# Four graph layers on eight cores: a multiply-and-add mask, VectorE's z for two tiles, and the witness moved

## What was changed

GpSimd makes the mask from `code` by a multiplication and an addition. VectorE makes z of layer 2's first two tiles (tile 0 in halves, then tile 1 whole); GpSimd begins at tile 2, after VectorE's. ScalarE's relu of tile 0 goes in halves, and the copy of `wh`'s second pair moves behind it. At layer 1's end the degrees and updates of the first four tiles go in pairs, and GpSimd adds their result to x. The witness passes of tiles 4 to 7, the reduction of their words and the row check move into layer 3's loop. TensorE runs 12 and then 3 dummy products at the start instead of 8, and 14 instead of 12 at layer 1's end.

```diff
+Z0_PARTS = ((0, 4), (4, 8))
@@ order_of
-    order += seen[0:2] + pool0[2:] + [("empty",) + p3] + seen[2:5] + pool1
+    order += seen[0:2] + pool0[2:] + [("empty",) + p3] + seen[2:4] + pool1
...
-    order += [("degree", 0, 4), ("update", 0, 4), ("degree", 4, 8), ("leaky", 0, 4), ("x_add", 0, 4)]
+    order += [("degree", 0, 2), ("update", 0, 2), ("degree", 2, 4), ("update", 2, 4), ("leaky", 0, 4), ("x_add", 0, 4),
+              ("degree", 4, 8)]
...
-    order += [("warm", 12, (1, 6, 8), OUT), ("stats", 2) + g0, ("rstd", 2) + g0, ("warm", 8, (2,) + g0, OUT)]
+    order += [("warm", 14, (1, 6, 8), OUT), ("stats", 2) + g0, ("rstd", 2) + g0, ("warm", 8, (2,) + g0, OUT)]
...
-    order += [("empty",) + t1, ("empty",) + t2, seen[5], ("empty",) + s0, ("fill",) + s2, ("fill",) + s1]
-    order += [("fill",) + w0, ("fill",) + w1, ("empty",) + s2, ("empty",) + s1, ("empty",) + w0, ("empty",) + w1]
+    order += [("empty",) + t1, ("empty",) + t2, ("empty",) + s0, ("fill",) + s2, ("fill",) + s1]
+    order += [("fill",) + w0, ("fill",) + w1, ("empty",) + s2, ("empty",) + s1, ("empty",) + w0]
...
-    beside = {(0, "A"): [("fill",) + w2, ("fill",) + w3, ("empty",) + w2, ("empty",) + w3, seen[6]],
+    beside = {(0, "A"): [("fill",) + w2, ("fill",) + w3, ("empty",) + w1, ("empty",) + w2, ("empty",) + w3],
...
-              (9, "D"): [("stats", 3) + g1, ("rstd", 3) + g1] + norm(3, *g0) + [seen[7]],
-              (10, "A"): [("witness_words",) if not all_types else ("none",)],
+              (9, "D"): [("stats", 3) + g1, ("rstd", 3) + g1] + norm(3, *g0),
...
-    beside = {(0, "A"): [("witness_rows",)], (2, "A"): [("witness_count",)], (4, "A"): [("witness_redo",)]}
+    beside = {(0, "A"): seen[4:6], (1, "A"): [seen[6]], (2, "A"): [seen[7]], (3, "A"): [("witness_words",)],
+              (4, "A"): [("witness_rows",)], (6, "A"): [("witness_count",)], (8, "A"): [("witness_redo",)]}
@@ GpSimd
+                        elif ev == ("x_add", 0, 4):
+                            pool.wait_ge(pooled, 1)
+                            nc.gpsimd.tensor_tensor(xs[:, 0:4, :], xs[:, 0:4, :], upd[:, 0:4, :], ALU.add
+                                                    ).then_inc(pool_added, 1)
...
-                            nc.gpsimd.tensor_scalar(minus[:, r, :], code[:, r, :], 0.0, MASKED, ALU.is_equal, ALU.mult
+                            nc.gpsimd.tensor_scalar(minus[:, r, :], code[:, r, :], -MASKED, MASKED, ALU.mult, ALU.add
...
-                        elif ev[0] == "front0" and ev[1] == 2 and ev[2] >= 1:
+                        elif ev[0] == "front0" and ev[1] == 2 and ev[2] >= 2:
                             _, _, t, g = ev
+                            if t == 2:
+                                wait_emptied(pool, rows_of("s_j", 2, 0, R))
+                                pool.wait_ge(minus_done, R)
+                                pool.wait_ge(z0_ready, len(Z0_PARTS) + 1)
@@ TensorE
-                        warm(8, out_ps)
+                        warm(12, out_ps)
+                        pe.wait_ge(x_in[1], 16)
+                        warm(3, out_ps)
@@ ScalarE
-                            nc.scalar.activation(pair(t), z[:, g % Z, :], ACT.Relu, bias=whv[:, t, D:D + 1], scale=4.0
-                                                 ).then_inc(relu2, 1)
+                            for b, e in Z0_PARTS if t == 0 else ((0, R),):
+                                ks = slice(b * P, e * P)
+                                if t == 0:
+                                    act.wait_ge(z0_ready, e * len(Z0_PARTS) // R)
+                                nc.scalar.activation(pair(t)[:, ks], z[:, g % Z, ks], ACT.Relu,
+                                                     bias=whv[:, t, D:D + 1], scale=4.0).then_inc(relu2, 1)
@@ VectorE
+                            elif (layer, b) == (2, 0):
+                                dve.wait_ge(pool_added, 1)
...
-                                for hf in range(2):
-                                    ks = slice(hf * HALF, (hf + 1) * HALF)
-                                    wait_emptied(dve, rows_of("s_j", 2, 4 * hf, 4 * hf + 4))
+                                for b, e in Z0_PARTS:
+                                    ks = slice(b * P, e * P)
+                                    wait_emptied(dve, rows_of("s_j", 2, b, e))
                                     nc.vector.tensor_tensor(z[:, g % Z, ks], s_j[:, ks], minus[:, t, ks], ALU.add
                                                             ).then_inc(z0_ready, 1)
+                                nc.vector.tensor_tensor(z[:, (g + 1) % Z, :], s_j[:, :], minus[:, t + 1, :], ALU.add
+                                                        ).then_inc(z0_ready, 1)
```

More of the change, by code:

```diff
@@ L301, in one_pass @@
             split_vals = [ev[1:] for ev in order if ev[0] == "split_val"]
+            degrees = [ev[1:] for ev in order if ev[0] == "degree"]
             rstds = [ev[1:] for ev in order if ev[0] == "rstd"]
@@ L332, in one_pass @@
             mean_done = sem(tag + "mean_done")
+            pool_added = sem(tag + "pool_added")
             own_done = sem(tag + "own_done")
@@ L526, in _ @@
                                                     ).then_inc(wb_step, 1)
-                        elif ev[0] == "front0" and ev[1] == 2 and ev[2] >= 1:
+                        elif ev[0] == "front0" and ev[1] == 2 and ev[2] >= 2:
                             _, _, t, g = ev
+                            if t == 2:
+                                wait_emptied(pool, rows_of("s_j", 2, 0, R))
+                                pool.wait_ge(minus_done, R)
+                                pool.wait_ge(z0_ready, len(Z0_PARTS) + 1)
                             pool.wait_ge(probs_ready, g - Z + 1)
[L531 to L537, removed]
+                            nc.gpsimd.tensor_tensor(z[:, g % Z, :], s_j[:, :], minus[:, t, :], ALU.add
+                                                    ).then_inc(z_ready, 1)
                         elif ev[0] == "relu" and ev[2] not in MASKED_ON_PE:
@@ L814, in _ @@
                             _, b, e = ev
-                            act.wait_ge(degree_done, e // 4)
+                            act.wait_ge(degree_done, degrees.index((b, e)) + 1)
                             for j in range(b, e):
@@ L872, in _ @@
                             _, _, t, g = ev
-                            act.wait_ge(*((z_ready, t + 1) if t else (z0_ready, 2)))
-                            if t == 0:
+                            if t >= 2:
+                                act.wait_ge(z_ready, t - 1)
+                            elif t == 1:
+                                wait_emptied(act, before(ev))
+                                act.wait_ge(z0_ready, len(Z0_PARTS) + 1)
+                            else:
                                 wait_emptied(act, before(ev))
@@ L1049, in _ @@
                             ins.then_inc(degree_done, 1)
-                            dve.wait_ge(degree_done, e // 4)
+                            dve.wait_ge(degree_done, degrees.index((b, e)) + 1)
                         elif ev[0] == "update":
@@ L1066, in _ @@
                             _, b, e = ev
+                            if b == 0:
+                                continue
                             dve.wait_ge(pooled, e // 4)
@@ L1114, in _ @@
                                 dve.wait_ge(minus_done, R)
-                                dve.wait_ge(probs_ready, g - Z + 1)
-                                for hf in range(2):
-                                    ks = slice(hf * HALF, (hf + 1) * HALF)
-                                    wait_emptied(dve, rows_of("s_j", 2, 4 * hf, 4 * hf + 4))
+                                dve.wait_ge(probs_ready, g + 1 - Z + 1)
+                                for b, e in Z0_PARTS:
+                                    ks = slice(b * P, e * P)
+                                    wait_emptied(dve, rows_of("s_j", 2, b, e))
                                     nc.vector.tensor_tensor(z[:, g % Z, ks], s_j[:, ks], minus[:, t, ks], ALU.add
                                                             ).then_inc(z0_ready, 1)
+                                nc.vector.tensor_tensor(z[:, (g + 1) % Z, :], s_j[:, :], minus[:, t + 1, :], ALU.add
+                                                        ).then_inc(z0_ready, 1)
                         elif ev[0] == "front1" and ev[1] == 2:
                             _, _, t, g = ev
-                            dve.wait_ge(relu2, t + 1)
+                            dve.wait_ge(relu2, t + len(Z0_PARTS))
                             settled(nc.vector.tensor_tensor_reduce(z[:, g % Z, :], z[:, g % Z, :], pair(t), 0.2, LOWEST,
                                                                    ALU.add, ALU.max, row_max[:, t:t + 1]))
-                            negated(g, row_max[:, t:t + 1], ALU.mult, -1024.0, 1.0 / 1024)
```

(2 more changed lines are left out.)

## What the kernel has to compute

```python
h = relu(layernorm(x)); x = x + L0(h, adj)
h = relu(layernorm(x)); x = x + L1(h, adj)
h = relu(layernorm(x)); x = x + L2(h, adj)
h = relu(layernorm(x)); x = x + L3(h, adj)

# L1: mean over neighbours
mask = (adj != 0); counts = mask.sum(axis=1)
pooled = einsum('boi,bod->bid', mask, nodes) / maximum(counts, 1)   # 0 where counts == 0
out = leaky_relu(nodes @ B + pooled @ W, 0.1)

# L2: attention from two vectors
Wh = h @ W;  s_i = Wh @ a_src;  s_j = Wh @ a_dst
e = leaky_relu(s_i[:, :, None] + s_j[:, None, :], 0.2)
out = softmax(where(adj == 0, -inf, e)) @ Wh

# L0 and L3: attention whose score form is picked by adj's value (8 and 4 forms)
```

## Baseline

| what | before |
|---|---|
| device time, median of 3 runs | 168.04 us (167.79 to 168.15) |
| the profiled execution's own time | 168.3 us |
| span of its slowest core (core 7) | 166.2 us |
| TensorE, VectorE, ScalarE, GpSimd busy | 83%, 77%, 63%, 53% |
| granted TensorE clock, 0 to 20 us | 0.83 |
| granted TensorE clock, 88 to 99 us | 0.96 |
| granted TensorE clock, 99 to 117.8 us | 0.84 |
| TensorE idle before layer 2's first transposes (96.86 us) | 4.06 us |
| TensorE idle before the dummy products at 81.02, before the transposes at 84.61 | 1.34 us, 1.54 us |
| `minus` on GpSimd, one tile | 3.66 us, 8 of them |

### Its profile

One profiled execution on the slowest core, in us unless ns is written; L12 is line 12 of the kernel. 1 busy time (PEld: TensorE's weight loads), 2 busy tenths in 40 slices (PEclk: granted clock), 3 DMA queues, 4 the chain that ended last, 5 costly groups with the idle time before them and its releaser, 6 DMA issues.

```text
span 166.2 us, 3480 instructions; the slowest of 8 cores (163.4 to 166.2 us)
## 1 busy us (share of the span) xinstructions
PE 137.3 (83%) x1255; PEld 111.2 (67%) x1255; DVE 127.7 (77%) x354; ACT 104.1 (63%) x198; POOL 88.1 (53%) x79
## 2 busy tenths in 40 slices
PE   6279899899979899799669349999999889997930
PEld 6255456477647688699558239999994467776830
DVE  1755788998898996699969974798997688889610
ACT  3235478883767676512084699697577898879500
POOL 1594581999997022992637978500349075650000
PEclk9965999999999999999999985899999999999996
DMA  5759990000000000000000000000000000002110
GB/s 129 163 106 120 154 160 11 0 0 4 2 0 0 4 0 4 4 4 0 0 0 4 0 0 0 0 4 0 4 0 4 0 0 0 4 0 63 34 34 8
DMA packets 3747, 4.25 MB, mean 26 GB/s; under 512 B 272, under 2 KB 2448, under 8 KB 3728
## 3 DMA queue, kind: packets, MB, share of 16 engines
q0 software_dynamic: 1152, 2.10, 8.6%
q1 hardware_dynamic: 2576, 1.90, 4.6%
HBM read 5.57 MB, written 0.52 MB: 37 GB/s over the span
## 4 chain that ended last, share of the span: by engine, by line
PE 57%; DVE 17%; ACT 8%; issue 7%; DMA 3%; POOL 2%; SPq 0%; ACTq 0%; DVEq 0%; POOLq 0%
PE turned L737 10%; PE out_ps L756 8%; PE scores L425 7%; PE scores L427 6%; PE scores L426 6%; DMA xs<-in_x 3%; PE out_ps L425 2%; PE scores L666 2%; PE out_ps L427 2%; PE out_ps L426 2%; DVE seen_words L1190 2%; PE scores L668 2%; DVE scores L1093 2%; POOL rstd L473 2%; DVE pT L1166 2%
## 5 line engine op out<-in xcount | busy, mean ns | idle before, releaser
L737 PE MATMUL turned<-ident,probs 128*128 128x128 f32 x192 | 26.6, 284 | 7.1 <-ACT probs L893 6.0
L511 POOL TENSOR_SCALAR minus<-code 128x1024 bf16<-128x1024 f16 x8 | 29.2, 3656 | 0.7
L893 ACT ACTIVATE probs<-z,exp_bias 128x1024 f32<-128x1024 f32 x24 | 27.6, 1151 | 2.6 <-DVE exp_bias L930 2.5
L737 PEld LDWEIGHTS turned<-ident,probs 128*128 128x128 f32 x192 | 22.5, 147 | 9.9 <-ACT probs L893 9.1
L473 POOL TENSOR_TENSOR rstd<-var_eps,minus_half 128x2 f32<-128x2 f32 (+1 forms) x11 | 10.3, 937 | 28.4 <-DVE minus_mean L985 28.4
L1166 DVE TENSOR_TENSOR pT<-turned,pT 128x512 f16<-128x512 f32 x32 | 20.5, 683 | 4.2 <-ACT pT L909 4.1
L909 ACT ACTIVATE pT<-turned 128x512 f16<-128x512 f32 x32 | 17.4, 598 | 5.0 <-PE turned L737 5.0
L425 PE MATMUL out_ps<-val_hi,pT 128*128 128x128 f16 x112 | 19.5, 219 | 0.5 <-DVE xs L1180 0.5
L427 PE MATMUL out_ps<-val_hi,pT 128*128 128x128 f16 x112 | 19.5, 219 | 0.0
L426 PE MATMUL out_ps<-val_lo,pT 128*128 128x128 f16 x112 | 19.5, 219 | 0.0
L536 POOL TENSOR_TENSOR z<-s_j,minus 128x1024 f32<-128x1024 f32 (+1 forms) x8 | 16.3, 2053 | 5.1 <-issue 3.2
(11 more groups left out here) (240 smaller groups left out, 356.1 us busy)
## 6 DMA issues: line engine op xcount, KB each, us to landing
code<-in_adj POOLq DMA_DIRECT2D x8, 256.0 KB, 9.6
xs<-in_x SPq DMA_DIRECT2D x2, 256.0 KB, 4.2
w_later<-in_later SPq DMA_DIRECT2D x1, 384.0 KB, 8.2
w_early<-in_early SPq DMA_DIRECT2D x1, 256.0 KB, 6.4
out_x<-xs SPq DMA_DIRECT2D x1, 256.0 KB, 2.3
w_early<-in_early SPq DMA_DIRECT2D x1, 195.5 KB, 7.5
out_x<-xs SPq DMA_DIRECT2D x1, 128.0 KB, 3.5
out_x<-xs SPq DMA_DIRECT2D x2, 64.0 KB, 1.6
```

Of the source, the lines that this page charges most:

```text
L511: nc.gpsimd.tensor_scalar(minus[:, r, :], code[:, r, :], 0.0, MASKED, ALU.is_equal, ALU.mult).then_inc(minus_done, 1)
L737: mm = nc.tensor.transpose(turned[:, hf, j * P:(j + 1) * P], probs[:, g % 2, c * P:(c + 1) * P], ident[:, :])
L893: nc.scalar.activation(probs[:, g % 2, :], z[:, g % Z, :], ACT.Exp, bias=exp_bias[:, g % 2:g % 2 + 1], accum_out=row_sum[:, g % 4:g % 4 + ...
```

## A guess before measuring

Where the change acts, chains from engine to engine, not busy time, set the end. Gains of 2.8 (layer 2's head), 1.2 (layer 1's end), 1.7 (clock) and 0.6 (start), less 1.7 (layer 3), give 4.6: 163.4 us, range 160.6 to 166.2.

## Measured

Run time went down by 2.7%.

The changed kernel takes 163.02 us (median of 4 runs, 162.72 to 164.04) against 167.91 us before: a ratio of 0.9729, with a 95% interval of 0.9686 to 0.9773. The profiled execution took 163.01 us, and its slowest core (core 5) spans 160.8 us. An execution that was slowed at a lower granted clock on some of its cores is left out of every median, such as the 166.74 us of the kernel with tile 1's z alone put back on GpSimd.

The account below looks back on a forecast made before the run.

Parts of the forecast that it names:

- The head of layer 2: Layer 2's head: without witness passes and GpSimd beside VectorE's z, first row maximum 3.0 us earlier, about 2.8 counted.
- The clock behind the pause: Layer 2's slow-clock stretch, up to 2.7 us: mostly goes as TensorE's pause shrinks to about 1.2 us; chance 0.65, counted 1.7.
- The start: Kernel's start: more dummy products may lift a slow clock at 8 to 16 us, 0.6 us in the mean.
- Layer 1's end: Layer 1's end: addition leaves VectorE, pairs let it and the leaky step run under the last products, 1.2 us earlier.
- Layer 3: Layer 3's head: three witness passes (2.07 us) before the first row maximum; with fourth pass and word reduction, 1.7 us lost.
- The mask: GpSimd's mask: the cheaper form, if it is cheaper on GpSimd, lies off the path.

## Review

### Why the prediction was right, and which of its terms were mis-sized

The forecast was 163.4 us, and the kernel took 163.02. The main cause of the 4.9 us is that two stretches in which TensorE stood idle and then worked at a low clock became shorter or went away. One is the head of layer 2, net of what the moved witness costs: with GpSimd's z (layer 2's masked scores) and the witness passes (VectorE's side work on the edge codes) put back the kernel took 166.19 us, 3.17 more. Of these, 0.9 us lie behind the last addition, unexplained. The other is the start: with the old eight dummy products the kernel took 165.81 us, 2.79 more. These two do not add up to the gain: the time is that of the slowest core, the low stretches fall on different cores in different kernels, and the runs that undo a part overlap.

**The head of layer 2: right, a little larger.** The forecast said that layer 2's first row maximum would come 3.0 us earlier, 2.8 of it kept. The stage before it fell from 13.15 to 9.92 us. It named two reasons, the additions of z beside GpSimd and a witness pass of 2.61 us, and did not part them. The runs did: with tile 1's z alone back on GpSimd the stage grew by 0.40 us, with the witness passes back as well by 3.22. So with GpSimd's z in place the witness passes made 2.8 of it. Beside GpSimd's additions a pass took 2.61 us and alone 0.69, so the two reasons are one where they meet; the passes put back with both tiles' z on VectorE were not run. In time, the kernel with tile 1's z alone put back took 163.74 us, 0.7 more, with ranges that overlap. The Trainium skill, in "GPSIMD Engine Reference", section "1. Specifications", says that GpSimd shares its SBUF interfaces with VectorE and contends with VectorE instructions that read two SBUF inputs; the trace agrees, with the same two-input pass at 0.69 and 2.61 us.

**The clock behind the pause: mechanism right, size too hopeful.** The pause before layer 2's first transposes shrank from 4.06 to 1.32 us, near the 1.2 forecast. The forecast took pauses of 1.3 and 1.5 us elsewhere that left the clock whole as its evidence, and counted on 1.7 us in the mean. The rest of layer 2 won 1.1 us on the median core, and three of eight cores still fell, with a mean granted clock of 0.62 to 0.69 from 92.6 to 97 us, after the same 1.32 us pause that left five cores at 1.00. The rest of layer 2 took 27.5 to 27.7 us on the three and 26.1 on the five. As the slowest core sets the time, the median's gain is not the kernel's: from the slowest core before to the slowest after it is 1.0 us. The step that missed is that one pause was counted. A second, of 1.08 us, follows behind the first transposes, and there the clock fell: the first transposes took 1.09 us on all eight cores, the second 1.95 to 1.97 on the three and 1.14 on the five. The Trainium skill, in "TensorE: Matmul & The Clock Gate", section "What's actually happening", says that the window of the activity monitor runs freely and isn't reset when a kernel starts. The traces fit that, with one program and one pause giving both of the two clock levels (1.2 and 2.4 GHz); no run here set the phase.

**The start: the right mechanism, mis-sized.** The forecast gave more dummy products 0.6 us, as the mean of a chance. The slow clock behind 8 us was no chance. The column of granted clocks shows it on six of the eight cores before, on five with the old eight products put back, and on none after the change. The products show it on all: four transposes near 10 us took 1.06 to 1.09 us on every core in both of these kernels, and 0.63 us on every core of the changed one. The term was 1.5 us on the median core, and 2.8 us of time when it was undone. On the slowest core before, layer 0's first products of 512 columns took 0.59 to 0.63 us each and 0.38 to 0.39 after; the row of granted clocks on the page before showed the dip, so this size could have been read from the profile.

**Layer 1's end: 0.9 instead of 1.2 us, and not by the named means alone.** The forecast put it down to the pairs of degrees and the addition on GpSimd. The stage became 0.88 us shorter, and undoing these two made it 0.84 longer. But putting a witness pass back into layer 1, with the pairs kept, also made it 0.48 longer (26.08 us instead of 25.60): the earlier degrees gain only if VectorE is free when TensorE has them ready, and with the third pass it isn't. The pairs and the addition alone won 0.40. The addition takes 1.27 us on GpSimd, as long as the 1.26 it took on VectorE, so the gain is what overlaps: the earlier leaky step, and VectorE's next degrees beside GpSimd's addition.

**Layer 3: right, 1.9 instead of 1.7 us.** Three passes took 2.48 us, not the 2.07 forecast, as one of them took 1.04 beside a subtraction on GpSimd. They stand in a gap of about 1.05 us, and the first row maximum came 1.4 us later; with the fourth pass and the reduction the layer lost 1.9 us. With the late passes left out the kernel took 161.37 us, 1.65 less.

**The mask: right that it is off the path.** The new form takes 1.04 us a tile on GpSimd instead of 3.64. That frees 21 us, and with the old form back layer 1 took 25.63 instead of 25.60 us and the kernel 163.40 us, a difference that the intervals don't part.

The total came closer than its terms: the start and the head were worth 0.9 and 0.4 us more than forecast, the clock, layer 1 and layer 3 0.6, 0.3 and 0.2 us less. That these misses cancelled is luck, and so is that a sum of medians over the cores came near the time of the slowest core.

### What to carry to other kernels

Side work that an engine does in order costs what it delays at its place, not its length: two witness passes cost about 2.8 us at the head of layer 2, four and their reduction 1.65 at the head of layer 3, a fifth pass in layer 1 0.48, while the four before it end 0.28 us before VectorE's next input is there. Before costing a pause of TensorE, look at every core and at the durations of the products behind it: the time comes from the core on which the clock fell, and the column of granted clocks read 1.00 on cores whose products were slow. A few dummy products in an idle stretch were worth 2.8 us here, nearly as much as the head of layer 2. A large saving of busy time need not show: 21 us less of mask on GpSimd moved the time by no more than the intervals allow.

### What the runs showed of the hardware

- The same instructions with the same pauses of TensorE (1.32 and 1.08 us) left five cores at the full clock, while three had a mean of 0.62 to 0.69 of it over the next 4.4 us, in one execution. With a pause of 4.06 us all eight fell. What decides between the cores is open.
- With eight dummy products ahead of it, four transposes near 10 us took 1.06 to 1.09 us on all eight cores, although the column of granted clocks reads 1.00 there on two cores of the kernel before; with 12 and 3 they took 0.63 us.
- On GpSimd, multiplication and addition over 128 x 1024 elements took 1.04 us, and comparison and multiplication of the same tile, in the same form of instruction, 3.64 us.
- A 128 x 512 int32 OR on VectorE took 0.69 us alone and 2.61 beside GpSimd's additions, which read two tensors. Beside GpSimd's old mask, which reads one, one of four took 1.41 us and the other three 0.68 to 0.69.
